# Layer-0 sampling: step positions copied to partitions by DMA through DRAM, and value terms summed by TensorE

**Profile.** One profiled execution on the slowest core, in us unless ns is written; L12 is line 12 of the kernel. 1 busy time (PEld: TensorE's weight loads), 2 busy tenths in 40 slices (PEclk: granted clock), 3 DMA queues, 4 the chain that ended last, 5 costly groups with the idle time before them and its releaser, 6 DMA issues.

```text
span 352.2 us, 6344 instructions
## 1 busy us (share of the span) xinstructions
PE 304.0 (86%) x2470; PEld 216.7 (62%) x2476; DVE 271.0 (77%) x569; ACT 192.7 (55%) x356; POOL 123.3 (35%) x102
## 2 busy tenths in 40 slices
PE   8889999899664978956888999788899998899993
PEld 7655877678644743422746847557577765577772
DVE  4692887979899865989757979669899999765561
ACT  1267778799310025834117936646576675665750
POOL 2049908382017710000111634201257532424343
PEclk9996999999897899998999999999999999899997
DMA  7700000000000380000000000000000000010000
GB/s 223 319 0 1 4 3 4 2 2 5 0 3 1 134 344 0 0 2 1 0 0 2 0 2 0 4 0 0 0 2 0 0 2 1 1 32 0 0 0 30
DMA packets 3365, 9.87 MB, mean 28 GB/s; under 512 B 315, under 2 KB 2491, under 8 KB 2824
## 3 DMA queue, kind: packets, MB, share of 16 engines
q1 hardware_dynamic: 3336, 9.48, 7.3%
HBM read 8.95 MB, written 0.52 MB: 27 GB/s over the span
## 4 chain that ended last, share of the span: by engine, by line
PE 37%; DVE 36%; issue 11%; ACT 7%; POOL 5%; DMA 2%; POOLq 0%; SPq 0%; ACTq 0%; DVEq 0%
PE ps L435 7%; PE ps L391 5%; PE ps L544 3%; DVE gmx L974 3%; PE ps L555 3%; DVE hidl L1169 3%; DVE xn L885 3%; POOL yT L1578 3%; POOL hidl L1557 2%; PE ps L445 2%; DMA maski<-in_mask_row 2%; PE ps L568 2%; PE ps L309 2%; DVE qab L851 2%; DVE prod L267 2%
## 5 line engine op out<-in xcount | busy, mean ns | idle before, releaser
L1399 ACT ACTIVATE steps<-ps,p 128x512 f32<-128x512 f32 x64 | 43.8, 696 | 23.1 <-PE ps L650 15.4
L435 PEld LDWEIGHTS ps<-tabs,steps 128*128 128x128 bf16 x1200 | 49.0, 101 | 9.0 <-issue 1.2
L1169 DVE TENSOR_TENSOR hidl<-steps,hidh 128x512 fp32r<-128x512 f32 x48 | 37.3, 789 | 17.2 <-ACT hidh L1227 16.5
L435 PE MATMUL ps<-tabs,steps 128*128 128x64 bf16 (+1 forms) x1200 | 50.1, 203 | 0.0
L1227 ACT COPY work<-ps 128x256 f32<-128x256 f32 (+2 forms) x78 | 36.3, 485 | 24.6 <-PE ps L435 11.5
L1272 ACT ACTIVATE steps<-ps 128x512 bf16<-128x512 f32 x81 | 44.5, 624 | 3.8 <-PE ps L391 3.6
L1557 POOL TENSOR_TENSOR hidl<-steps,hidh 128x512 fp32r<-128x512 f32 x16 | 20.6, 1288 | 65.3 <-DVE hidh L1163 65.3
L309 PE MATMUL ps<-wsel,identb 128*128 128x512 bf16 x117 | 30.0, 395 | 9.1 <-DVE gmx L974 5.7
L391 PE MATMUL ps<-tT,sel 81*128 81x512 bf16 x100 | 30.8, 402 | 6.9 <-DVE steps L791 2.9
L1450 POOL TENSOR_TENSOR rstd<-var,mhalf 128x4 f32<-128x4 f32 x8 | 8.1, 1014 | 65.7 <-DVE var L753 65.6
L1227 ACT COPY xT<-ps 128x512 f32<-128x512 f32 (+1 forms) x11 | 6.0, 545 | 43.0 <-PE ps L303 28.0
(11 more groups left out here) (226 smaller groups left out, 633.0 us busy)
## 6 DMA issues: line engine op xcount, KB each, us to landing
work<-in_w SPq DMA_DIRECT2D x2, 2048.0 KB, 9.7
sel<-in_sel SPq DMA_DIRECT2D x1, 1600.0 KB, 10.5
p<-in_pack SPq DMA_DIRECT2D x1, 1184.0 KB, 12.8
p<-in_pack SPq DMA_DIRECT2D x1, 599.5 KB, 5.1
xr<-in_x_rows SPq DMA_DIRECT2D x1, 512.0 KB, 4.1
out<-qs SPq DMA_DIRECT2D x2, 256.0 KB, 2.6
coef<-in_coef SPq DMA_DIRECT2D x1, 385.0 KB
wsel<-in_wsel SPq DMA_DIRECT2D x1, 256.0 KB, 12.9
```

The lines of the kernel that those rows point to most:

```text
L435: ins = mm(ps[:, 4 + q, (o * HO + h0) * 32:(o * HO + h1) * 32], steps[:, u % 2, i, q * P:q * P + P], tabs[:, b, part, at * 32:(at + h1 - h ...
L1169: v.tensor_tensor(hidl[:, n % 2, j, :], hid[:, j, :], hidh[:, n % 2, j, :].bitcast(F32), ALU.subtract).then_inc(hid_l, 1)
L1399: s.activation(hid[:, j, :], bank(3 + m % 4 if m % 4 < 3 else 0), ACT.Gelu, bias=f2("b1")[:, e * EJ + j:e * EJ + j + 1]).then_inc(h_sb, 1)
```

**Starting point.**

- median of 3 runs: 354.49 us (354.36 to 356.86)
- the profiled execution's own time: 354.04 us
- its span in the trace: 352.2 us
- mean granted TensorE clock: 0.961
- busy: PE, PEld, DVE, ACT, POOL: 304.0, 216.7, 271.0, 192.7, 123.3 us
- first and last sampling matmul begin (L435): 30.4 and 99.6 us
- unit 2 begins: 45.2 us
- score product (L267, 128x256), mean: 0.415 us, 38 of them from 38 us on
- softmax pieces of batch 0 in the chain of waits: 65.4 to 68.6 us
- best slice of the DMA queues: 344 GB/s
- early projection of four tiles (L404): 110.77 to 112.85 us

**Computes.**

```python
K = ctx @ Wk.T + bk; V = ctx @ Wv.T + bv; Qp = layernorm(x) @ Wq.T + bq      # 16 heads of 8
off   = Qp @ Woff.T + boff                               # [B, Q, 16 heads, 5 samples]
loc_x = mod(ref + off + loc, sign_lens)                  # ref = -3..1, loc = the row's number
ix    = ((loc_x / 76 * 2 - 1 + 1) * 77 - 1) / 2
x0 = floor(ix); dx = ix - x0
sk = 0.5 * ((1 - dx) * gather0(K, x0) + dx * gather0(K, x0 + 1))
sv = 0.5 * ((1 - dx) * gather0(V, x0) + dx * gather0(V, x0 + 1))
attn = softmax_over_samples(Qh / sqrt(8) . sk)
x = x + (sum_over_samples(attn * sv)) @ Wo.T + bo
# then: layer-0 quantized feed-forward, layer-1 attention, layer-1 mixture of 8 experts
```

**Modification.** For units 2 to 9 the spread matmuls are left out. The positions `tT` (80 rows of 512, bf16) of a batch are stored to DRAM, and from there each head's two rows per unit (heads h and h+8) are copied to that head's 80 partitions, in five fetches of 12 DMAs (one fetch for unit 2, one each for units 3+4, 5+6, 7, 8+9). A step is then made in place, SBUF to SBUF, for both halves of the heads at a time (128x1024): three of the five by ScalarE (Sign with a bias), two by VectorE (add, is_gt). A head now has 80 places in the table. The order of positions becomes head, sample, half. Values and weights are stored half-major, and the sums of the weighted values of all eight tiles are matmuls against the identity, ten per tile, which also transpose; VectorE's value sums are gone. The four tiles of batch 0 are summed between quarters of units 7 and 8, and projected in unit 9. GpSimd makes the second batch's table after the positions, the scale work between the value weightings, and the layer-1 key blocks earlier. The weights w1 and w2 are fetched after the last sampling matmul.

```diff
-RH = KNOTS + 1
+RH = KNOTS + 2
+SYM = (0, 1, 2)
+SPREAD = 2
+FETCH = ((0, 2, 3), (0, 3, 5), (1, 0, 2), (1, 2, 3), (1, 3, 5))
-SELS = NK * ZT
+SELS = SPREAD * ZT
+RUNS = [(t, h, max(0, h * RH - t * P), min(P, h * RH + RH - t * P)) for t, (h0, h1) in enumerate(TH) for h in range(h0, h1)]
...
-        steps = sb("steps", [P, 2, ZT, S], BF16)
+        places_out = nc.dram_tensor("places", (B, HK, S), BF16, kind="Internal").ap()
+        steps = sb("steps", [P, 2, TO, 2, S], BF16)
+        slots = work[:, 10240:20480].bitcast(BF16).rearrange("p (s t o q) -> p s t o q", s=4, t=TO, o=2)
...
-        SUMS = ((6, 3), (7, 1), (7, 3), (8, 2))
+        SUMS = ((7, 1), (7, 3), (8, 1), (8, 3))
+        LATE_FETCH = (1, 4)
...
# sync engine
-            sp.dma_start(sel[:], sel_in).then_inc(sel_in_s, 16)
+            sp.dma_start(sel[:, 0:SELS, :], sel_in).then_inc(sel_in_s, 16)
...
+            def store_positions(b):
+                sp.wait_ge(tT_sb, b + 1)
+                sp.dma_start(places_out[b], tT[0:HK, b * S:b * S + S]).then_inc(pos_stored, 16)
+                sp.wait_ge(pos_stored, 16 * (b + 1))
+            def fetch(i):
+                b, k0, k1 = FETCH[i]
+                for t, h, r0, r1 in RUNS:
+                    c = 2 * NK * h
+                    src = places_out[b, c + 2 * k0:c + 2 * k1, :].rearrange("(k o) q -> k (o q)", o=2)
...
+                    sp.dma_start(dst, src.partition_broadcast(r1 - r0)).then_inc(spread_in[i], 16)
+            store_positions(0)
+            fetch(0)
+            fetch(1)
+            store_positions(1)
+            sp.wait_ge(smp_ps, 4 * 2)
+            fetch(2)
+            fetch(3)
+            sp.wait_ge(smp_ps, 4 * 4)
+            fetch(4)
+            sp.wait_ge(smp_ps, 4 * len(UNITS))
             sp.dma_start(w1[:], w1_in).then_inc(w1_in_s, 16)
...
# TensorE
+            def context_sum_T(t):
+                b, q = t // QT, t % QT
+                for i in range(2 * NK):
+                    ins = mm(ps[:, b, q * P:q * P + P], smp[:, b, q, i // 2, i % 2, :], ident,
+                             start=(q == 0 and i == 0), stop=(i == 2 * NK - 1), skip_group_check=True)
...
-                    if u + 1 < len(UNITS):
+                    if u + 1 < SPREAD:
                         for i in range(cuts[q], cuts[q + 1]):
                             spread(u + 1, i)
-                    if u == NK - 2 and q == 2:
...
-                        positions_T(1, 7)
+                    if u == 2 and q == 1:
+                        positions_T(1, 0)
+                    if (u, q) in SUMS:
...
+                        pe.wait_ge(val_done, j + 1)
+                        ins = context_sum_T(j)
...
+                    if u == len(UNITS) - 1 and q == 2:
+                        project0(0)
...
             pe.wait_ge(wab_done, 2)
             keep_warm(6, identb[:], warm)
+            pe.wait_ge(val_done, QT + 1)
+            context_sum_T(4)
+            keep_warm(5, identb[:], warm)
+            pe.wait_ge(val_done, QT + 2)
+            context_sum_T(5).then_inc(cT_ps, 1)
+            keep_warm(4, identb[:], warm)
             project0(1)
             pe.wait_ge(wab_done, 3)
-            keep_warm(10, identb[:], warm)
-            context_T(2)
+            keep_warm(6, identb[:], warm)
+            for n, t in enumerate((7, 6)):
+                pe.wait_ge(val_dve, n + 1)
+                ins = context_sum_T(t)
...
# VectorE
+            def step_pair(u, t):
+                dve.wait_ge(spread_in[fetch_of(u)], 16 * len(RUNS))
+                x = slot(u)[:, t, :, :].rearrange("p o q -> p (o q)")
+                v.tensor_scalar(x, x, f1("edge")[:, t:t + 1], 0.0, ALU.add, ALU.is_gt).then_inc(step_dve, 1)
...
-                    if u + 1 < len(UNITS) and q < len(mine):
-                        step_tile(u + 1, mine[q])
+                    if u + 1 < SPREAD:
+                        step_tile(u + 1, 2 * q + 1)
+                    elif u + 1 < len(UNITS) and q - (2 if u in LATE_FETCH else 0) in (0, 1):
+                        step_pair(u + 1, (3, 4)[q % 2])
                     score_part(u, q)
...
-                    if (u, q) in SUMS:
...
-                        ins = value_sum(0, j)
...
-            value_sum(1, 3)
-            dve.wait_ge(val_done, QT + 1)
-            value_sum(1, 2).then_inc(ctx_done, 1)
+            for q in (3, 2):
+                weigh_values(v, 1, q).then_inc(val_dve, 1)
...
# ScalarE
+            def step_pair(u, t):
+                act.wait_ge(spread_in[fetch_of(u)], 16 * len(RUNS))
+                x = slot(u)[:, t, :, :].rearrange("p o q -> p (o q)")
+                s.activation(x, x, ACT.Sign, bias=f1("edge")[:, t:t + 1]).then_inc(step_act, 1)
...
+                    elif u + 1 < len(UNITS) and q - (1 if u in LATE_FETCH else 0) in SYM:
+                        step_pair(u + 1, q - (1 if u in LATE_FETCH else 0))
                     act.wait_ge(smp_ps, 4 * u + q + 1)
```

More of the change, by code:

```diff
@@ L162, in build @@
         xTl = split_over("xTl", [P, T], prod_at)
-        vprod = work[:, :].rearrange("p (b n s) -> p b n s", b=B, s=16)
         cr = xn
@@ L199, in build @@
         prod_done, scored = sem("prod_done"), sem("scored")
-        wab_done, val_done, term_done = sem("wab_done"), sem("val_done"), sem("term_done")
-        ctx_done, cT_ps, cT_sb, o_ps = sem("ctx_done"), sem("cT_ps"), sem("cT_sb"), sem("o_ps")
+        wab_done, val_done, val_dve = sem("wab_done"), sem("val_done"), sem("val_dve")
+        cT_ps, cT_sb, o_ps = sem("cT_ps"), sem("cT_sb"), sem("o_ps")
+        pos_stored = sem("pos_stored")
+        spread_in = [sem(f"spread_in{i}") for i in range(len(FETCH))]
         wqs_done, wdq_done, wT_ps, wT_sb = sem("wqs_done"), sem("wdq_done"), sem("wT_ps"), sem("wT_sb")
@@ L240, in dve_makes, with unit_steps, slot, fetch_of @@
         def dve_makes(n):
-            return n % ZT in DVE_Z.get(n // ZT, DVE_USUAL)
-        def steps_of(n, mine):
-            return sum(dve_makes(i) == mine for i in range(n))
+            return ORDER[n % ZT][0] not in SYM
+        def unit_steps(u, mine):
+            whole = sum(dve_makes(i) == mine for i in range(ZT)) * min(u + 1, SPREAD)
+            return whole + max(0, u + 1 - SPREAD) * sum((t not in SYM) == mine for t in range(TO))
+        def slot(u):
+            place = (0, 1, 2, 3, 4, 0, 1, 5, 2, 3)[u]
+            return steps[:, place, :, :, :] if place < 2 else slots[:, place - 2, :, :, :]
+        def fetch_of(u):
+            b, k = UNITS[u]
+            return [i for i, (b_, k0, k1) in enumerate(FETCH) if b_ == b and k0 <= k < k1][0]
+        def by_head(x):
+            return x.rearrange("p t (c h) -> p t c h", h=HO)
+        def head_first(x):
+            return x.rearrange("p t (h c) -> p t c h", h=HO)
+        def weigh_values(engine, b, q):
+            vals = smp[:, b, q, :, :, :].rearrange("p k s (h d) -> p (k s h) d", d=HD)
+            share = wab[:, q, :, :, :].rearrange("p k s h -> p (k s h)").unsqueeze(2).broadcast_to([P, NK * 2 * H, HD])
+            return engine.tensor_tensor(vals, vals, share, ALU.mult)
         def chunks(a, k0, k1):
@@ L387, in spread @@
                 n = u * ZT + i
+                t, o = ORDER[i]
                 if n >= 4:
                     mine = dve_makes(n - 4)
[L390 to L398, removed]
+                    pe.wait_ge(step_dve if mine else step_act, sum(dve_makes(j) == mine for j in range(n - 3)))
+                mm(bank(n % 4), sel[0:HK + 1, k * ZT + 2 * t + o, :], tT[:, b * S:b * S + S], start=True, stop=True).then_inc(z_ps, 1)
+            def context_sum_T(t):
[3 more added lines that the diff above has]
+                             start=(q == 0 and i == 0), stop=(i == 2 * NK - 1), skip_group_check=True)
+                return ins
             def project0(n):
@@ L837, in weight_scales @@
                 v.reciprocal(wqs[:, 2, :], wqs[:, 1, :]).then_inc(wqs_done, 1)
-            for i in DVE_Z[0]:
-                step_tile(0, i)
+            for i in range(ZT):
+                if dve_makes(i):
+                    step_tile(0, i)
             def score_part(u, q):
@@ L1510, in _ @@
             pool.wait_ge(tq_done, 2)
-            link(g.tensor_tensor(dx[:, half, :], x, tq[:, half, 0:HK], ALU.subtract))
+            link(g.tensor_tensor(by_head(dx[:, half, :]), head_first(x), head_first(tq[:, half, 0:HK]), ALU.subtract))
             g.tensor_scalar(dx[:, half, :], dx[:, half, :], 0.5, 0.0, ALU.mult, ALU.add).then_inc(dx_done, 1)
-            pool.wait_ge(wqs_done, 1)
+            pool.wait_ge(tab_f, 4)
+            link(g.tensor_copy(tabs[:, 1, 0, :], tabf[:, 1, :]))
+            for part in (1, 2):
+                link(g.tensor_tensor(tabf[:, 1, :], tabf[:, 1, :], tabs[:, 1, part - 1, :], ALU.subtract))
+                ins = g.tensor_copy(tabs[:, 1, part, :], tabf[:, 1, :])
+                if part == 1:
+                    link(ins)
+                else:
+                    ins.then_inc(tab_pool, 1)
             pool.wait_ge(xn_done, 2)
```

(38 more changed lines are left out.)

134 lines of the change are left out of this document (43 added, 91 removed).

**Estimate beforehand.** Sampling was taken as TensorE-bound before, and set by TensorE, VectorE and ScalarE together after. 354.5 - 8 (sampling) + 1 (fetch of units 5 and 6) - 3 (behind the sampling) = 344.5 us, range 336 to 354.

**After the run.** New time over old: 1.0161, so slower.

| | before | after |
|---|---|---|
| median | 354.43 us | 359.91 us (357.17 to 362.52, 4 runs) |
| ratio to before | | 1.0161, 95% interval 1.0101 to 1.022 |
| profiled execution | 354.04 us, span 352.2 us | 359.09 us, span 357.6 us |
| last sampling matmul begins | 99.6 us | 110.9 us |
| second residual addition begins (end of the layer-0 attention) | 124.47 us | 130.59 us |

What follows compares the result with a forecast made beforehand.

Steps and rivals of the forecast that it cites:

- the price of the second batch's position fetch: Before unit 5: the fetch of units 5 and 6, queued behind the store of the second positions, may cost 1 us.
- The spreading leaves TensorE and a unit takes about 4.7 us: Sampling, units 2 to 9: 17.4 us of spreading leaves TensorE; a unit falls from 6.33 to about 4.7 us.
- three engines together: Sampling, per unit: TensorE 4.2 us, VectorE 4.5 and ScalarE 4.6 together set the unit's time.
- A unit's data takes 4 to 6 us: Sampling fetches: 10.5 MB of copies, 1.3 MB a unit, take 4 to 6 us for each unit.
- the two rates that it named: For the fetches: selection table 1.6 MB in 10.5 us at a busy queue, and the page's best slice, 344 GB/s.
- The context sums of batch 0 are hidden no better than VectorE's value sums, and 46 us for the units in place of 54.4: Sampling, units 2 to 9: four new TensorE context sums mostly hidden no better than value sums; 8 us gained.
- The prediction's own 3 us a tile: Context sums on TensorE in sampling: about 3 us per query tile, from 20 taking 6.5 us at a lowered clock.
- 38 + 6, then 46: Sampling: 38 us for eight units, about 6 of VectorE softmax work and weight scales, then 46 taken with context sums.
- VectorE's double step of 0.6 us: Sampling, per unit: two VectorE double steps from SBUF, estimated at 0.6 us each, within its 4.5 us.
- 3 us gained behind the sampling: Tail: early projection (2.1 us) and two value sums of 2.34 us leave, two context sums enter; 3 us gained.
- The way to the other side: Sampling: copies at only 130 GB/s need 81 us, units starve, kernel 360 us; slower by over 1% given 0.15.

**Why the prediction was wrong.**

The prediction was 344.5 us, faster; measured were 359.9 us, slower by 1.6%. The step that failed is the price of the second batch's position fetch: the prediction gave it 1 us, and TensorE stood for 10.3 us before unit 5. The main cause is the copying of the positions by DMA, in two ways. First, the data came late: from 62.5 to 72.7 us TensorE waited for steps whose fetch was issued late, behind the store of the second batch's positions, and took 14.7 us from its first issue to its last byte. With that store's input made one unit earlier and nothing else changed, 5.7 us came back, and the kernel was as long as before the change (ratio 0.9999). Second, the traffic itself makes TensorE stand, for 3.6 us at 78.0 us in the changed kernel: the kernel before the change, with copies of the same number and size added that nothing waits for, took 2.1% or 7.3 us more (ratio 1.0206), with three stands of 1.8 to 2.2 us at places where it waits for no data. The two are not independent, and no run gives each one's share in the changed kernel. A third term was too small in the sum: the context sums of batch 0 stood on TensorE's path with 9.2 us, for which it had room for 2.

As a sum over the eight units, from unit 2's first matmul at 47.2 us to unit 9's last at 111.1: 63.9 us passed, where 46 and the 1 of the fetch were forecast. 33.6 us are 960 matmuls at 35 ns, 9.2 the context sums, 10.3 the wait before unit 5, 3.6 the stand behind it, about 5 what matmuls took longer at a lowered clock, and about 2 small waits and four tiles' projection.

Point by point:

- **The spreading leaves TensorE and a unit takes about 4.7 us.** Right in size. In the last three units, from 88.2 to 111.1 us, 22.9 us passed, 9.2 of them context sums; the remaining 13.7 us are 4.6 us a unit, against 6.33 before. TensorE alone set the pace there (from 88.2 to 98.0 us it was busy for 9.8 us, ScalarE for 5.05), not three engines together.
- **A unit's data takes 4 to 6 us.** The rate was about right: 1.3 MB at the 211 to 246 GB/s of the slices are 5.3 to 6.2 us. (Of the two rates that it named, the selection table's 1.6 MB in 10.5 us would give 8.4 us and the best slice 3.8 us; 4 to 6 us is a choice between them.) The prediction held it against a unit's time of 4.7 us and did not draw the conclusion that the data is the slower of the two. Nor did it ask what 10.5 MB in flight do to the engines beside them: it took the traffic for free. By the traces they delay TensorE's own instructions: each stand in the middle of a quarter ended 1.2 to 1.6 us behind the end of a 16 KB packet of the kind "instruction" (packet 78.76 to 80.12 us, next matmul 81.59 us in the changed kernel).
- **The fetch of units 5 and 6 behind the store may cost 1 us.** This is the step that failed. The prediction gave no time to the store's own input. The second batch's positions were transposed only in the second quarter of unit 2, and that unit had been held up itself (TensorE stood 3.9 us before it, from 43.3 us, in the end on VectorE's step of 2.65 us beside GpSimd, which ended at 47.15 us; the profile puts this wait under "issue" too, but it has a reason in the program). So the queue idled from 38.3 to 51.6 us while units 3 and 4 were eaten up. Then came the store (2.2 us), twelve issues of 0.31 to 1.55 us each (7.2 us), and 7.5 us until the last bytes landed. With the bytes of units 5, 6, 8 and 9 nearly all left out, the first step of unit 5 still came only 4 us sooner, and 6.1 us came back in all by the ratio, the least certain one of these (the traffic's own cost is in that): a fetch has a serial price (positions, store, issues) as well as a price in bytes.
- **The lowered clock after a wait** was not in the sum. Behind the stand the granted clock was 0.53 for 3.3 us, and 55 sampling matmuls took 60 ns each, not 35.
- **The context sums of batch 0 are hidden no better than VectorE's value sums, and 46 us for the units in place of 54.4.** Mis-sized: 2.31 us for each of four tiles were measured, 9.2 us in all. The prediction's own 3 us a tile make 12, and its sum (38 + 6, then 46) had room for about 2. With nine tenths of these matmuls left out the kernel took 1.8% less (6.5 us), and 1.2% less (4.2 us) with the positions early in both. So moving the sums from VectorE (2.34 us a tile before) to the engine that sets the pace looks like a loss inside the sampling; putting them back was not tried.
- **VectorE's double step of 0.6 us.** 0.48 us with GpSimd idle, 1.33 us in the mean of the twelve others and 2.65 us at most. It was not the main cause: with most of GpSimd's work kept off SBUF the twelve fell to a median of 0.48 us, the sampling ended 3.6 us sooner (the change had made it end 11.3 us later), and TensorE still stood for 9.8 us before unit 5. That profiled execution took 359.7 us as against 359.1. The GpSimd work that this edit moved behind the sampling slowed VectorE's softmax there instead, and together with the early positions it made the kernel 4.4 us slower than the early positions alone.
- **3 us gained behind the sampling.** Right in kind, and more than forecast: from the last sampling matmul to the second residual addition 24.9 us passed before and 19.7 after, 5.2 us less. Against it stands the sampling's end, 11.3 us later (110.9 for 99.6 us). 11.3 - 5.2 is 6.1 us, which is 124.47 to 130.59; the rest of the kernel gave back 0.7 us, and the span grew by 5.4.
- **The way to the other side** that the prediction named, starving units and 360 us, came true in its size but only in part by its cause. It assumed 130 GB/s all along, so a wait in every unit. The engines moved 211 to 246 GB/s; one wait of 10.3 us, made by order, the traffic's stand and the context sums did it. That 360 us was met is luck.

The Trainium skill, "SBUF — State Buffer", section "SBUF: two separate sides", describes VectorE and GpSimd as sharing one pair of ports under an exclusive lock, which an operation on VectorE needs when it runs in a two-port mode or, against a GpSimd operation that reads SBUF, has two inputs there. The traces agree: the bf16 step from SBUF went from 0.39 to 2.65 us beside a GpSimd addition of 2.34 us, and the softmax's products with two SBUF inputs from 0.33 to 2.36 us, while the reduce with one input kept its 0.42 to 0.43 us. The 2.65 us step ended 0.37 us behind the addition.

The same page, section "Door 1: The DMA port swizzle", states that a transfer to a part of the partitions covers only a part of the DMA ports; its example of 64 partitions reached 196 GB/s. The fetches here write runs of 16 to 80 partitions and ran at 211 to 246 GB/s, where the weights for all 128 partitions reached 344 GB/s in one slice before the change. That agrees in direction, but several of the twelve copies of a fetch are in flight at once (0.43 us to issue one, 6 us until it lands), and together they write all 128 partitions; no run here separates this from other reasons, such as the copying of the same rows 80 times.

What stays open: why the instruction packets come so late. In the changed kernel the packet that ended the 3.6 us stand began at 78.76 us, 18.7 us behind the end of the one before it, with the DMA engines busy throughout (0.92 and more from 54 to 81 us); that it had to stand behind the copies is likely, but TensorE itself stood still for ten of these us, and no run moves the packet. Open too: what the fetch would cost if the stores of both batches were issued together at the start, and whether another split of the rows raises its rate. Neither was tried.

**What to carry to other kernels.**

A DMA of this size is not free even where nobody waits for it: try its traffic alone, beside the old kernel, before building on it. Where an engine stands in the middle of straight-line work and the profile names no releaser, look for packets of the kind "instruction" just before it goes on. When work is replaced by a DMA, write out the time line of its whole serial chain (what makes the source, the store, each issue, the bytes, what is made of them) beside the time at which the consumer wants it, for every fetch and not for the mean; a faster consumer brings that time forward. Price a job that is moved between engines on the engine that receives it, at the place where it will stand: here 9.2 us went to the engine that sets the pace from one where the same sums had been mostly hidden (the eight units took 3.8 us more than TensorE's own 50.6 us). And look at what GpSimd does under every VectorE operation that reads two tensors, or reads bf16, from SBUF, since moving GpSimd's work only moves the collision.

**What the runs showed of the hardware.**

- 10.5 MB of row copies that nothing waits for made TensorE stand three times, 5.9 us together, where no data was missing, lowered its clock behind one stand (0.83 from 44 to 54 us) and cost 7.3 us.
- TensorE's instructions come by DMA in packets of 16 KB, one for every 256 instructions. While the copies ran they came late, and TensorE stood for 1.0 to 4.1 us, 14 times in eight runs, always after an instruction whose number is 193 above a multiple of 256 and until 1.2 to 1.6 us behind the packet's end.
- A GpSimd tensor operation held up a VectorE product of two SBUF inputs (0.33 us became 2.36 us, ending 0.2 us behind GpSimd's) and a bf16 step from SBUF (0.39 us became 2.65 us, ending 0.4 us behind), but no reduce with one input (0.42 us in all 40).
- A small store queued behind large fetches waits for them. The store of 80 KB took 2.2 us from issue to the first fetch behind it when the queue was empty, and 4.5 us when it was issued while the rows of units 3 and 4 were still landing (6.3 us in another run).
- The issue of one such DMA took 0.31 to 0.63 us of its queue, now and then 1.5 us, so sixty of them hold the queue for over 30 us.
- After a stand of 10 us TensorE's granted clock was 0.53 for the next 3.3 us.
